# Two-layer graph network in one core: start, table load and last row rearranged

## The diff under test

- ScalarE's queue, not GpSimd's, issues the load of `w_nodes`.
- Root's activation table is loaded at the first tile of row 1, not behind the sigmoid; VectorE's four gate steps move there too.
- Blocks 0 and 1 of x are loaded ahead of tile 0, and both are projected before tile 0 is multiplied. The 2 warm matmuls behind projection 0 are dropped, and those ahead of it are 4 and 4, not 4 and 2.
- Tile 0 is multiplied half by half, the high and the low features with each half.
- In the last row the variance, the root, the reciprocal and the shift are computed once for the four parts, not in two halves; ScalarE's queue stores the first half of the output, SyncE's the second.

```diff
@@ -29,7 +29,8 @@
 HALVES = 2
 HALF_COLS = TILE_COLS // HALVES
 HALF_CHUNKS = TILE_CHUNKS // HALVES
-WARM = 4, 2, 2
+BLOCKS_FIRST = 2
+WARM = 4, 4
 
 
 
...
@@ -269,7 +266,8 @@
         @block.sync
         def _(sp):
             sp.dma_start(lin_w[:, :, :], lin_WT).then_inc(weights_in, 16)
-            sp.dma_start(x_cols[:, 0, :], xT[:, 0:BLOCK]).then_inc(x_in[0], 16)
+            for t in range(BLOCKS_FIRST):
+                sp.dma_start(x_cols[:, t, :], xT[:, t * BLOCK:(t + 1) * BLOCK]).then_inc(x_in[t], 16)
             for n in range(HALVES):
                 cols = slice(n * HALF_COLS, (n + 1) * HALF_COLS)
                 sp.dma_start(raw(0)[:, cols], adj_tiles[0, :, cols]).then_inc(first_in[n], 16)
...
@@ -282,14 +280,12 @@
                     sp.wait_ge(tile_used, free[1])
                 if p:
                     sp.dma_start(raw(slot), adj_tiles[b * TILES + tile, :, :]).then_inc(tile_in[slot], 16)
-                for t in (1, 2) if p == 0 else (p + 2,):
-                    if t < TILES:
-                        sp.dma_start(x_cols[:, t, :], xT[:, t * BLOCK:(t + 1) * BLOCK]).then_inc(x_in[t], 16)
+                if p + 2 < TILES:
+                    t = p + 2
+                    sp.dma_start(x_cols[:, t, :], xT[:, t * BLOCK:(t + 1) * BLOCK]).then_inc(x_in[t], 16)
                 if p == RING:
                     sp.dma_start(agg_w[:, :], W_agg).then_inc(agg_w_in, 16)
             last = LAYER1_ROWS[-1]
-            sp.wait_ge(half_normed, 1)
-            sp.dma_start(out[:, last * SUBS:last * SUBS + END_SUBS, :], stage[:, 0:END_SUBS, :]).then_inc(last_out_done, 16)
             sp.wait_ge(end_normed, 1)
             sp.dma_start(out[:, last * SUBS + END_SUBS:(last + 1) * SUBS, :],
                          stage[:, END_SUBS:SUBS, :]).then_inc(last_out_done, 16)
...
@@ -297,7 +293,6 @@
 
         @block.gpsimd
         def _(pool):
-            pool.dma_start(w_sb[:, :], w_nodes).then_inc(w_in, 16)
             nc.gpsimd.memset(ident[:, :], 0.0).then_inc(ident_zero, 1)
             nc.gpsimd.memset(eps[:, :], EPS).then_inc(eps_made, 1)
             nc.gpsimd.memset(part[:, :, LAST:FEAT], 0.0).then_inc(zero_made, 1)
...
@@ -324,9 +319,9 @@
         @block.scalar
         def _(act):
             act.dma_start(neigh_w[:, :], neigh_W).then_inc(neigh_in, 16)
+            act.dma_start(w_sb[:, :], w_nodes).then_inc(w_in, 16)
             act.wait_ge(w_in, 16)
             nc.scalar.activation(gate[:, :], w_sb[:, :], ACT.Sigmoid).then_inc(gate_made, 1)
-            nc.scalar.preload_act_table(ACT.Sqrt)
             act.wait_ge(g_summed, 1)
             nc.scalar.copy(g_raw[:, :], turned[:, 0:FEAT]).then_inc(g_copied, 1)
 
...
@@ -406,17 +401,19 @@
                 return nc.scalar.copy(adj_hi[:, 0, cols], raw(0)[:, cols])
 
             input_hi(0)
+            input_hi(1)
+            project_hi(0)
             first_cast(0).then_inc(first_hi_made, 1)
-            project_hi(0)
             first_cast(1).then_inc(hi_made, 1)
             residual(0)
-            input_hi(1)
             input_hi(2)
             for p in range(1, len(JOBS) + TAIL):
                 if p < len(JOBS):
                     slot, loads, _ = PLACES[p]
                     if 0 < p < TILES:
                         project_hi(p)
+                    if p == ROW_END[0]:
+                        nc.scalar.preload_act_table(ACT.Sqrt)
                     act.wait_ge(tile_in[slot], 16 * loads)
                     if p >= HI_BUFS:
 
...
@@ -440,16 +437,16 @@
                     done = nc.scalar.activation(part[:, s, :], end_turned[e][:, s, :], ACT.Relu,
                                                 scale=gate[:, last * SUBS + s:last * SUBS + s + 1])
                 done.then_inc(half_relu, 1)
-            for e in range(ENDS):
-                subs = slice(e * END_SUBS, (e + 1) * END_SUBS)
-                act.wait_ge(half_vare, e + 1)
-                nc.scalar.activation(std[:, subs], vare[:, subs], ACT.Sqrt).then_inc(half_std, 1)
+            act.wait_ge(vare_made, BLOCKS)
+            nc.scalar.activation(std[:, :], vare[:, :], ACT.Sqrt).then_inc(std_made, 1)
             act.wait_ge(out_done, 16 * (BLOCKS - 1))
-            act.wait_ge(half_shift, 1)
+            act.wait_ge(shift_made, BLOCKS)
             for s in range(END_SUBS):
                 done = nc.scalar.activation(stage[:, s, :], ybuf[:, s, :], ACT.Identity, bias=shift[:, s:s + 1],
                                             scale=rstd[:, s:s + 1])
             done.then_inc(half_normed, 1)
+            act.wait_ge(half_normed, 1)
+            act.dma_start(out[:, last * SUBS:last * SUBS + END_SUBS, :], stage[:, 0:END_SUBS, :]).then_inc(last_out_done, 16)
 
         @block.vector
         def _(dve):
...
@@ -461,14 +458,16 @@
             dve.wait_ge(first_w_hi_made, 1)
             nc.vector.tensor_tensor(first_w_lo, first_w_flat, first_w_hi.bitcast(F32),
                                     ALU.subtract).then_inc(first_w_lo_made, 1)
-            dve.wait_ge(gate_made, 1)
-            nc.vector.tensor_scalar(keep[:, :], gate[:, :], -1.0, 2.0, ALU.mult, ALU.add).then_inc(kept_made, 1)
-            dve.wait_ge(kept_made, 1)
-            nc.vector.reciprocal(keep[:, :], keep[:, :]).then_inc(inv_kept_made, 1)
-            dve.wait_ge(inv_kept_made, 1)
-            nc.vector.tensor_tensor(gate[:, :], gate[:, :], keep[:, :], ALU.mult).then_inc(gate_scaled, 1)
-            nc.vector.scalar_tensor_tensor(out=eps_kept[:, :], in0=keep[:, :], scalar=EPS, in1=keep[:, :],
-                                           op0=ALU.mult, op1=ALU.mult)
+
+            def gates():
+                dve.wait_ge(gate_made, 1)
+                nc.vector.tensor_scalar(keep[:, :], gate[:, :], -1.0, 2.0, ALU.mult, ALU.add).then_inc(kept_made, 1)
+                dve.wait_ge(kept_made, 1)
+                nc.vector.reciprocal(keep[:, :], keep[:, :]).then_inc(inv_kept_made, 1)
+                dve.wait_ge(inv_kept_made, 1)
+                nc.vector.tensor_tensor(gate[:, :], gate[:, :], keep[:, :], ALU.mult).then_inc(gate_scaled, 1)
+                nc.vector.scalar_tensor_tensor(out=eps_kept[:, :], in0=keep[:, :], scalar=EPS, in1=keep[:, :],
+                                               op0=ALU.mult, op1=ALU.mult)
 
             def input_lo(t):
                 dve.wait_ge(x_hi_made, t + 1)
...
@@ -553,17 +552,19 @@
                                                adj_hi[:, 0, cols].bitcast(F32), ALU.subtract)
 
             input_lo(0)
+            input_lo(1)
+            project_lo(0)
             dve.wait_ge(first_hi_made, 1)
             first_split(0).then_inc(first_lo_made, 1)
-            project_lo(0)
             dve.wait_ge(hi_made, 1)
             first_split(1).then_inc(lo_made, 1)
-            input_lo(1)
             input_lo(2)
             for p in range(1, len(JOBS) + TAIL):
                 if p < len(JOBS):
                     if 0 < p < TILES:
                         project_lo(p)
+                    if p == ROW_END[0]:
+                        gates()
                     dve.wait_ge(hi_made, p + 1)
                     if p >= LO_BUFS:
                         dve.wait_ge(tile_used, p - LO_BUFS + 1)
...
@@ -596,22 +597,20 @@
                 subs = slice(e * END_SUBS, (e + 1) * END_SUBS)
                 dve.wait_ge(half_relu, e + 1)
                 nc.vector.tensor_tensor(ybuf[:, subs, :], ybuf[:, subs, :], part[:, subs, :], ALU.add).then_inc(half_y, 1)
+            for e in range(ENDS):
+                subs = slice(e * END_SUBS, (e + 1) * END_SUBS)
                 dve.wait_ge(half_y, e + 1)
                 nc.vector.bn_stats(stats[:, subs, :].rearrange("p s k -> p (s k)"),
                                    ybuf[:, subs, :].rearrange("p s f -> p f s")).then_inc(half_stats, 1)
-                dve.wait_ge(half_stats, e + 1)
-                nc.vector.scalar_tensor_tensor(out=vare[:, subs], in0=stats[:, subs, 2], scalar=1.0 / FEAT,
-                                               in1=eps_kept[:, last * SUBS + e * END_SUBS:last * SUBS + (e + 1) * END_SUBS],
-                                               op0=ALU.mult, op1=ALU.add).then_inc(half_vare, 1)
-            dve.wait_ge(half_std, 1)
-            nc.vector.reciprocal(rstd[:, 0:END_SUBS], std[:, 0:END_SUBS]).then_inc(half_rstd, 1)
-            dve.wait_ge(half_rstd, 1)
-            nc.vector.scalar_tensor_tensor(out=shift[:, 0:END_SUBS], in0=stats[:, 0:END_SUBS, 1], scalar=-1.0,
-                                           in1=rstd[:, 0:END_SUBS], op0=ALU.mult, op1=ALU.mult).then_inc(half_shift, 1)
-
-            dve.wait_ge(half_std, 2)
-            nc.vector.reciprocal(rstd[:, END_SUBS:SUBS], std[:, END_SUBS:SUBS]).then_inc(half_rstd, 1)
-            dve.wait_ge(half_rstd, 2)
+            dve.wait_ge(half_stats, ENDS)
+            nc.vector.scalar_tensor_tensor(out=vare[:, :], in0=spread, scalar=1.0 / FEAT, in1=eps_kept[:, nodes],
```

(27 more changed lines are left out.)

## The program it belongs to

```
x = layernorm(x + [x, (adj @ (x @ neigh_W.T)) / (adj.sum(1) + 1)] @ lin_W.T)
s = sigmoid(w)
x = layernorm(x + s * relu(adj @ x @ W_agg) + (1 - s) * x)
```

## The kernel as it stood

| | |
|---|---|
| time, median of 3 runs | 1464.7 us (1464.32 to 1465.52) |
| the profiled execution's time | 1464.04 us |
| its span in the profile | 1461.7 us |
| TensorE matmuls busy (PE) | 1446.5 us, 99% |
| VectorE busy (DVE) | 1044.6 us, 71% |
| ScalarE busy (ACT) | 890.9 us, 61% |
| the chain that ended last | PE 98%, DVE 1%, ACT 1% |

### Profiler output for the unedited kernel

How to read it: one execution, slowest core, us unless ns; L and a number is a source line. 1 busy time by engine, 2 the same in 40 slices (tenths; PEclk the granted TensorE clock), 3 DMA queues, 4 the chain that set the end, 5 groups by cost and what they waited for, 6 DMA issues and landing times.

```text
span 1461.7 us, 16452 instructions
## 1 busy us (share of the span) xinstructions
PE 1446.5 (99%) x6550; PEld 1202.7 (82%) x6550; DVE 1044.6 (71%) x758; ACT 890.9 (61%) x731; POOL 25.9 (2%) x56
## 2 busy tenths in 40 slices
PE   7999999999999999999999999999999999999998
PEld 6888888888888888888888888888888888888886
DVE  5888786686574655646464646445898989998998
ACT  6877676565464554535353535344778778777876
POOL 0000000000000000000000000000000000000000
PEclk9999999999999999999999999999999999999999
DMA  8889997797686866767575757567999999999990
GB/s 304 303 341 356 350 371 302 282 358 265 263 315 216 304 230 257 264 225 262 207 282 195 285 201 276 192 238 304 422 420 407 389 405 387 382 411 387 387 383 30
DMA packets 65483, 444.39 MB, mean 304 GB/s; under 512 B 7600, under 2 KB 8240, under 8 KB 13440
## 3 DMA queue, kind: packets, MB, share of 16 engines
q1 hardware_dynamic: 61632, 431.45, 77.2%
q0 software_dynamic: 3632, 11.83, 2.2%
q10 hardware_dynamic: 144, 0.07, 0.0%
HBM read 435.19 MB, written 8.13 MB: 303 GB/s over the span
## 4 chain that ended last, share of the span: by engine, by line
PE 98%; DVE 1%; ACT 1%; DMA 0%; issue 0%; ACTq 0%; DVEq 0%; POOLq 0%
PE acc L737 25%; PE acc L718 25%; PE acc L719 25%; PE h_ps L718 7%; PE h_ps L737 7%; PE h_ps L719 7%; PE h_ps L644 2%; PE turned L661 1%; DVE adj_lo L570 1%; PE turned L656 0%; DMA w_sb<-w_nodes 0%; ACT adj_hi L425 0%; PE acc L675 0%; ACT L329 0%; PE acc L678 0%
## 5 line engine op out<-in xcount | busy, mean ns | idle before, releaser
L570 DVE TENSOR_TENSOR adj_lo<-ring,adj_hi 128x2048 fp32r<-128x2048 f32 x303 | 693.8, 2290 | 365.2 <-ACT adj_hi L425 364.1
L425 ACT CAST adj_hi<-ring 128x2048 fp32r<-128x2048 f32 x303 | 580.2, 1915 | 473.8 <-PE h_ps L719 285.5
L718 PE MATMUL acc<-adj_hi,h 128*128 128x512 f32 x1020 | 398.7, 391 | 0.2 <-ACT adj_hi L425 0.2
L719 PE MATMUL acc<-adj_hi,h 128*128 128x512 f32 x1020 | 397.2, 389 | 0.0
L737 PE MATMUL acc<-adj_lo,h 128*128 128x512 f32 x1020 | 273.0, 389 | 0.3 <-DVE adj_lo L570 0.3
L570 DVE TENSOR_TENSOR adj_lo<-late_ring,adj_hi 128x2048 fp32r<-128x2048 f32 x103 | 235.8, 2289 | 33.3 <-ACT adj_hi L425 32.3
L425 ACT CAST adj_hi<-late_ring 128x2048 fp32r<-128x2048 f32 x103 | 197.2, 1915 | 64.4 <-PE acc L719 51.9
L718 PE MATMUL acc<-adj_hi,x_hi 128*128 128x512 f32 x604 | 236.4, 391 | 0.0
L719 PE MATMUL acc<-adj_hi,x_lo 128*128 128x512 f32 x604 | 235.1, 389 | 0.0
L737 PEld LDWEIGHTS acc<-adj_lo,h 128*128 128x128 f32 x1020 | 191.3, 188 | 40.9 <-DVE adj_lo L570 1.2
L718 PEld LDWEIGHTS acc<-adj_hi,h 128*128 128x128 f32 x1020 | 191.6, 188 | 39.6 <-issue 0.6
(11 more groups left out here) (92 smaller groups left out, 454.9 us busy)
## 6 DMA issues: line engine op xcount, KB each, us to landing
ring<-adj_tiles SPq DMA_DIRECT2D x303, 1024.0 KB, 5.6
late_ring<-adj_tiles SPq DMA_DIRECT2D x103, 1024.0 KB, 7.5
x_cols<-xT SPq DMA_DIRECT2D x16, 256.0 KB, 6.6
partials<-stage POOLq DMA_DIRECT2D x15, 256.0 KB, 3.9
partial_in<-partials POOLq DMA_DIRECT2D x15, 256.0 KB, 6.8
out<-stage POOLq DMA_DIRECT2D x15, 256.0 KB, 6.0
ring<-adj_tiles SPq DMA_DIRECT2D x2, 512.0 KB, 6.8
out<-stage SPq DMA_DIRECT2D x2, 128.0 KB, 1.8
```

Of the source, the lines that this page charges most:

```text
L425: nc.scalar.copy(adj_hi[:, p % HI_BUFS, :], raw(slot)).then_inc(hi_made, 1)
L570: nc.vector.tensor_tensor(adj_lo[:, p % LO_BUFS, :], raw(PLACES[p][0]), adj_hi[:, p % HI_BUFS, :].bitcast(F32), ALU.subtract).then_inc(lo_ ...
L718: nc.tensor.matmul(bank_[:, :], feat_hi[:, chunk + k, :], hi, start=(first and k == 0), stop=False)
L719: done = nc.tensor.matmul(bank_[:, :], feat_lo[:, chunk + k, :], hi, start=False, stop=(p == LAST_JOB and k == TILE_CHUNKS - 1))
```

## Expected

The prediction took TensorE to bound nearly the whole span (98% of the chain of waits), so gains come only at the ends: 1464.7 - 4.6 (head) + 0.7 (row 1) - 0.2 (end) = 1460.6 us, range 1459.3 to 1462.3.

## Measured

About level: a run takes 0.40% less time than it did.

The changed kernel took 1459.55 us (median of 6 runs, 1457.9 to 1459.89), the kernel before beside it 1465.11 us (median of 6): 5.56 us less. The ratio is 0.9960, with a 95% interval of 0.9947 to 0.9973; of 1465.11 us that is 5.9 us less, between 4.0 and 7.8. The prediction was 4.1 us less, with a range of 2.4 to 5.4.

What follows compares the result with a forecast made beforehand.

Steps and rivals of the forecast that it cites:

- Row 1: Start of row 1: the table load ahead of the first tile's cast delays VectorE's split, about 0.7 us lost.
- the end: Last row: joined steps and two store queues make the last store's issue about 1459.3 instead of 1459.53, 0.2 us less.
- The head's two terms: Kernel start: first projection 3.65 us earlier, and 0.85 us from dropped warm matmuls; together written as about 4.6 us.
- The start of the first projection: Head: earlier gate input, with table load and gate steps gone, starts it near 7.7 instead of 11.35, 3.65 us less.
- The order of the start: Head: dropping the warm matmuls behind the first projection saves 0.85 us; projection 1 itself only moves.
- The way to no gain: Head: gate's input still lands near 6.4 us, giving 1462.2 us; chance of within 0.2% was 0.16, of slower 0.02.

## Looking back

### Why the prediction named the right causes and fell short in size

The main cause of the gain: tile 1's first low-part matmul, from which TensorE hardly waits again, comes 6.28 us earlier (18.19 instead of 24.47 us). Of that, 4.48 us are the earlier start of the first projection (6.87 instead of 11.35), and 1.80 us the shorter way from there to tile 1 (11.32 instead of 13.12). Row 1 takes 0.94 back, the end gives 0.26: 5.60 us by the traces, 5.56 by the medians. That the two agree so closely is partly chance, as the traced execution lost another 0.60 us later on. Predicted were 4.1. The head's two terms were both too small: 3.65 and 0.85 us, which add up to 4.50 and were written as 4.6, against 4.48 and 1.80.

- The start of the first projection: right in its causes, 0.83 us short. The prediction took the weights' product as ready at 5.28 us as before, with ScalarE's copy of it at about 5.3, and put the start at 7.7. The product was ready at 4.25 (3.48 + 0.77): GpSimd no longer issues a load ahead of the identity matrix that the first warm matmuls need, so these began at 1.55 us instead of 2.77. The gate's input came at 4.31 us, near the forecast 4, and the copy at 4.47, right behind the gate's sigmoid. The steps from there to the projection took 2.40 us, as forecast. So the copy still stands behind the gate's input: without warm matmuls that input landed at 4.86, and the start came 0.55 us later. With the queue alone moved, the start was at 9.24 us (2.11 earlier) and the kernel 2.0 us faster (0.6 to 3.4); table and gate steps off the head gave the other 2.37 (9.24 - 6.87). With the table load alone put back the start was 1.40 us later. The 4.48 us hold for these two executions: in another execution with the old queue the gate's input landed 1.5 us earlier than in the profile before. The table load is 1.28 us of ScalarE's time in every trace here; the Trainium skill, page "ScalarE: Activation LUTs", section "What ACT_TABLE_LOAD costs", gives about 1283 ns for it, and this agrees.
- The order of the start: this is the step that failed. The prediction credited only the dropped warm matmuls, 0.85 us, and said that projection 1 itself "only moves", which puts its move at nothing. But the move ended a wait that held up tile 1's cast: ScalarE works its list in order, and in the kernel before the cast stood behind the copy of projection 1's result, for which ScalarE waited 2.36 us until 19.70, as projection 1 stood behind tile 0's eight high-part matmuls. In the changed kernel that copy ran at 12.71 us without a wait. The whole term measured 1.80 us in the changed kernel. With the old order put back there, and the dropped matmuls left out, tile 1 came 0.85 us later. With two blocks projected ahead and the 2 warm matmuls dropped as the only change, the way from the first projection to tile 1 took 10.83 us instead of 13.12, and the kernel was 2.5 us faster (interval 1.2 to 4.0). Of these 2.29 us the matmuls' 0.85 leave 1.44 for the move. The changed kernel shows less of it since there tile 1's cast, no longer held up by projection 1, waits 0.62 us for tile 1's load; 0.85 and 0.62 add up to 1.47.
- TensorE's pace at the start, which the prediction did not mention, doubled, and in the new order it bought next to nothing. Without any warm matmul the projections ran at half pace and tile 1's mark moved by 0.38 us only, with a start 0.55 us later. With the new order the head waits for ScalarE's list and for tile 1's load, which lets the cast start at 13.91 us. The chain of waits of the changed kernel now leads from the mark back to that load's issue at 3.55 us and not to the projections, so by this trace a still earlier projection alone would gain nothing there.
- Row 1: the loss and its mechanism were named, with 0.7 us predicted and 0.94 measured. VectorE's split waited 0.32 us for the cast that the table load had delayed, after its gate steps were done. With the table load taken out of row 1, 0.43 us of the loss stayed, as VectorE's gate steps, which the change put there too, then stood directly ahead of the split: the table load alone takes 0.51 us with it. With neither in row 1 nothing is lost: with only the queue or only the order changed the stretch took 61.38 and 61.40 us, before 61.39.
- The end: 0.2 us predicted, 0.26 measured.
- The way to no gain, a late landing of the gate's input on the new queue, did not happen: it landed by 4.3 to 4.9 us in all five traces of kernels that used that queue.

### What to carry to other kernels

When a piece of work is moved forward in one engine's list, look at what stood behind it in the lists of the other engines: here the move freed a cast, and that was worth 0.85 us in the changed kernel and about 1.4 by itself, more than the 0.85 forecast for the matmuls that were dropped. Follow the head of a kernel up to the first point from which the bounding engine no longer waits, and compare kernels at that mark; single executions wander by one or two microseconds later on, where loads come late. By the traces, a table load moved out of a waiting head paid 1.63 us there and cost 0.51 in a busy stretch, though the measured times are too close to show it. So it is worth asking which small steps must be in the head at all, and then giving each of those moved a place with slack of its own: the gate steps, put beside the table load, left 0.43 us of the loss when the load was taken away.

### What the runs showed of the hardware

TensorE's pace is not in the granted clock of these profiles. The windows view of 2.85 us of projections in the kernel before and of 2.83 us in the changed one (busy us and number of instructions by engine, granted clock, DMA share, GB/s):

```profile
11.35:14.20 2.85, 2.85 (x13) 2.85 (x14) 0.98 (x1) 0.00 (x0) 0.00 (x0) 1.00 1.02 424
```

```profile
6.87:9.70 2.83, 2.83 (x24) 2.83 (x24) 1.21 (x2) 0.95 (x3) 0.00 (x0) 1.00 0.98 366
```

Both read 1.00, but 13 matmuls fill the first and 24 the second. The rows say which level it was: 256 columns took 0.21 us before, that is 1.2 columns per ns and the level of 1.2 GHz, and 0.12 us after, 2.1 columns per ns and near the level of 2.4 GHz. The idle time ahead of the projections went with it: 0.92 us in the changed kernel and 1.06 with the old order put back, at the full pace; 2.51 with the table back, 3.17 without warm matmuls, 3.70 and 4.31 with one part alone, and 5.22 before, all at half pace at first. These runs do not separate the idle time from the matmuls that ran ahead of it. While the projections ran on, the pace rose: with only the order changed, two matmuls of 256 columns took 0.63 us at 10.36 us and 0.40 at 13.55. The Trainium skill, page "TensorE: Matmul & The Clock Gate", section "Part 1: The HAM clock gate", says that throttled is the default state and that activity releases it; the paces here agree.

The landing of a small load wanders: the same 32 KB issued by GpSimd's queue ended ScalarE's wait at 6.46 us in one execution and at 4.95 in another; by ScalarE's queue it was 4.29 to 4.86 us in five kernels.
